# A gated cross-attention and feed-forward block, unrolled with one written order of steps per engine, its input transposed by VectorE

### Which function is being tuned?

```python
def reference(x, ctx, mask, g_xattn, g_ffn, rms_scale, q_w, kv_w, out_w, W1, b1, W2, b2):
    xn, mn = rmsnorm(layernorm(x), rms_scale), rmsnorm(ctx, rms_scale)
    q = rope(einsum('BTD,NDH->BTNH', xn, q_w), S + arange(T)) * 64 ** -0.5
    k, v = einsum('BSD,cKDH->cBSKH', mn, kv_w); k = rope(k, arange(S))
    probs = softmax(where(mask, q @ k, MASK_FILL))
    x = x + tanh(g_xattn) * einsum('BTNH,NHD->BTD', probs @ v, out_w)
    h = gelu(layernorm(x) @ ternary(W1).T + b1)       # 256 -> 1024
    return x + tanh(g_ffn) * (h @ ternary(W2).T + b2) # 1024 -> 256
```

### What was edited?

The loop is gone: every engine's whole run is written out as a list of calls (`q(g, t)`, `scores(g, t)`, `ffn_in(g, c)`, ...), each with its waits. In the list the steps of several groups are mixed, and feed-forward products of group g stand among the attention steps of groups g+1 and g+2.

- `x` is loaded twice: as rows, for the residual and the statistics, and as 32x32 blocks (pieces of 128 B), whose transpose by VectorE gives `xT`. The mean of the layer norm goes into the query weights (`centre_wq`), and 1/std into a rotation table per group (`rope_table`).
- Probabilities take 160 columns a head, the last six zero, so five chunks of 128 without a packed tail; `strip` holds the values between zeros, from which `vw` of a chunk is made with the heads that it meets.
- Keys and values are made per batch (`ctx_T`, `kv`, `k_T`, `v_T`, `vw`), for later batches within the run.
- The low part of the transposed input moves to GpSimd (for the first group it stays on VectorE). Three buffers replace two for `x` and `x1`.

The diff, cut to its core:

```diff
+    x_blocks = x.rearrange("b (h a r) (k q c) -> (b h) q r k a c", h=2, r=BLK, k=KD, c=BLK)
...
         # sync queue
+            load_ctx(0)
...
+            sp.dma_start(wq_raw, wq.rearrange("(k p) n -> p k n", p=P)).then_inc(wq_in, 16)
...
+            load_x(0)
...  (rq_tab, w1, w2)
+            load_x(1)
+            load_blocks(1)          # waits for both transposes of group 0
+            load_ctx(1)
+            load_x(2)
+            load_blocks(2)
...
         # gpsimd
-                    main, tail = prob[t][:, :, 0:P], prob[t][:, :, P:S]
-                    pool.tensor_tensor(main, main, inv.to_broadcast([P, H, P]), ALU.mult)
-                    pool.tensor_tensor(prob_tail[:, t, :, 0:TAIL], tail, inv.to_broadcast([P, H, TAIL]),
-                                       ALU.mult).then_inc(prob_done, 1)
+                pool.tensor_tensor(prob[t][:], prob[t][:], inv.to_broadcast([P, H, SP]), ALU.mult).then_inc(prob_done, 1)
+            def x_lo(g, k):
+                pool.wait_ge(xT_hi_set, KD * g + k + 1)
...
+                pool.tensor_tensor(xT_lo[:, k, :], xT[:, k, :], xT_hi[:, k, :], ALU.subtract).then_inc(xT_lo_set, 1)
...
         # scalar
+            def load_weights():
+                for q in range(NT):
+                    act.dma_start(z_sb[BLK * q:BLK * (q + 1)].rearrange("p k (a c) -> p k a c", c=BLK),
+                                  x_blocks[0][q]).then_inc(z_in, 16)
+                act.dma_start(ident_sb[:], ident).then_inc(ident_in, 16)
...
+            load_weights(); ctx_squares(0); gates_tanh(); wo_high(); x_hi(0, 0); sum_weights(0); ctx_squares(2)
+            x_hi(0, 1); sum_weights(1); kk_high(0); vw_high(0, 0); q_hi(0, 0); x_hi(1, 0); q_hi(0, 1); x_hi(1, 1)
...
         # vector
-                for t in range(NT):
-                    dve.tensor_scalar(xn[:, t, :], x_sb[p][:, t, :], mv1[:, t, 0:1], r1[:, t:t + 1],
-                                      ALU.subtract, ALU.mult).then_inc(xn_done, 1)
+            def x_transpose(g, k):
+                dve.wait_ge(z_in, 16 * NT * (g + 1))
...
+                dve.transpose(xT[:, k, :], z_sb[:, k, :]).then_inc(xT_set, 1)
...
+            set_up(); ctx_copy(0); scale_wkv(); mask_to_bias(); scale_wq(); bn_first(0); k_rope(0); x_transpose(0, 0)
+            v_split(0); x_transpose(0, 1); k_add(0); x_lo_first(0); stats1(0); split_wo(); centre_wq(); x_lo_first(1)
...
         # tensor
+            keep_warm(20)
+            ctx_T(0); kv(0); v_T(0); wq_mean(); keep_warm(0); ctx_T(2); totals(); q(0, 0); q(0, 1); k_T(0); vw(0, 0)
+            q_T(0, 0); q(0, 2); q_T(0, 1); q(0, 3); scores(0, 0); vw(0, 1); q_T(0, 2); kv(2); scores(0, 1); vw(0, 2)
...
+            q(5, 2); p_T(4, 3); ffn_in(3, 3); ffn_in(3, 4); q_T(5, 0); attend(4, 2); ffn_in(3, 5); q(5, 3)
+            ffn_in(3, 6); q_T(5, 1); scores(5, 0); ffn_in(3, 7); attend(4, 3); q_T(5, 2); ffn_out(3, 0); scores(5, 1)
...
```

More of the change, by code:

```diff
@@ L100, in flamingo_block @@
         r1 = sb("r1", [P, NT])
[L101 to L104, removed]
+        rq_now = [sb(f"rq_now{p}", [P, NT, 3, HALF]) for p in range(2)]
+        q_cos = [sb(f"q_cos{t}", [P, D]) for t in range(NT)]
         q_sin = [sb(f"q_sin{j}", [P, D]) for j in range(2)]
@@ L118, in flamingo_block @@
         mr2 = sb("mr2", [P, NT])
+        x1n = sb("x1n", [P, NT, D])
         x1nT_hi = sb("x1nT_hi", [P, KD, GT], F32R)
         x1nT_lo = sb("x1nT_lo", [P, KD, GT], F32R)
[L122 to L126, removed]
         h_all = sb("h_all", [P, 4 * GT])
@@ L130, in flamingo_block @@
         hT_lo = sb("hT_lo", [P, NF, GT], F32R)
[L133 to L167, removed]
+        w_raw = [h_all[:, :], x1_all[:, NT * D:]]
+        w_abs = hT_hi[:].rearrange("p c t -> p (c t)")[:, 0:KD * F]
+        PIECE = GT
+        PIECES = KD * F // PIECE
+        w_low = [hT_lo[:, n, :] for n in range(2 * PIECES)]
+        wq_raw = x1_all[:, 0:KD * H * C].rearrange("p (k n) -> p k n", k=KD)
+        wq_s = x1_all[:, KD * H * C:2 * KD * H * C].rearrange("p (k n) -> p k n", k=KD)
+        wo_raw = x1n[:]
         def psum(name):
@@ L223, in present @@
[L223 to L234, removed]
@@ new lines, in flamingo_block @@
+        ctx_in = [sem("ctx_in0"), sem("ctx_in1")]
+        x_in = [sem(f"x_in{p}") for p in range(3)]
+        out_done = [sem(f"out_done{p}") for p in range(3)]
+        ctx_zeroed, ones_set, half_set, pads_set, gate_set, mask_set, b2_set = (
+            sem(n) for n in ("ctx_zeroed", "ones_set", "half_set", "pads_set", "gate_set", "mask_set", "b2_set"))
+        scale1_set, wkv_set, wq_scaled, wq_centred, wq_hi_set, wq_set, wo_hi_set, wo_set = (
+            sem(n) for n in ("scale1_set", "wkv_set", "wq_scaled", "wq_centred", "wq_hi_set", "wq_set", "wo_hi_set",
+                             "wo_set"))
@@ L335, in _, with load_ctx @@
-            loop(sp, step)
-            for p in range(2):
-                sp.wait_ge(out_done[p], 16 * B)
-                sp.wait_ge(last_out_done[p], 16 * B)
+            def load_ctx(b):
+                j = b % 2
+                if b >= 2:
+                    sp.wait_ge(ctxT_filled, b - 1)
+                    sp.wait_ge(ctx_squared, 2 * b - 2)
+                sp.dma_start(ctx_sb[j][:, 0, :], ctx_main[b]).then_inc(ctx_in[j], 16)
+                if b < 2:
+                    sp.wait_ge(ctx_zeroed, b + 1)
+                sp.dma_start(ctx_sb[j][0:TAIL, 1, :], ctx_tail[b]).then_inc(ctx_in[j], 16)
@@ new lines, in store @@
+            def store(g):
+                for first in (0, 2):
+                    if g == LAST and first:
+                        sp.wait_ge(t_done, len(T_TURNS) + 2)
+                    elif g == LAST:
+                        sp.wait_ge(m_done, len(M_TURNS) + 2)
+                    else:
+                        sp.wait_ge(m_done, m_turn("y", g, first + 1) + 1)
+                    sp.dma_start(out_g[g][:, first:first + 2], x1[g % 3][:, first:first + 2]).then_inc(
+                        out_done[g % 3], 16)
@@ L341, in _ @@
+            load_x(1)
[3 more added lines that the diff above has]
+            load_blocks(2)
+            load_ctx(2)
+            load_ctx(3)
+            load_x(3)
+            load_blocks(3)
+            for g in range(NG):
+                if g + 4 < NG:
+                    load_x(g + 4)
+                    load_blocks(g + 4)
+                store(g)
+            for p in range(3):
+                sp.wait_ge(out_done[p], 32 * len(range(p, NG, 3)))
         @block.gpsimd
@@ new lines, in gates_tanh, with ctx_squares @@
+            def gates_tanh():
+                act.wait_ge(half_set, 1)
+                act.wait_ge(gate_in, 16)
+                nc.scalar.activation(gate[:], gate_raw[:], ACT.Tanh).then_inc(gate_set, 1)
+            def ctx_squares(g):
+                b, j = g // 2, g // 2 % 2
+                act.wait_ge(ctx_in[j], 32 * (b // 2 + 1))
+                if b >= 2:
+                    act.wait_ge(ctx_ms_set, b - 1)
+                for t in range(2):
+                    if 2 * b + t:
+                        act.wait_ge(ctx_squared, 2 * b + t)
+                    nc.scalar.activation(ctx_junk[:], ctx_sb[j][:, t, :], ACT.Square,
+                                         accum_out=ctx_ss[j][:, t:t + 1]).then_inc(ctx_squared, 1)
@@ new lines, in warm_exp, with warm_gelu, exps @@
+            def warm_exp():
+                nc.scalar.activation(warm[:, 0:1], neghalf[:, 0:1], ACT.Exp)
+            def warm_gelu():
+                nc.scalar.activation(warm[:, 1:2], neghalf[:, 0:1], ACT.Gelu)
+            def exps(g, t):
+                for h in range(H):
+                    act.wait_ge(s_masked, H * (NT * g + t) + h + 1)
+                    e = nc.scalar.activation(prob[t][:, h, 0:S], s_neg[t % 2][:, h, :], ACT.Exp,
+                                             bias=s_min[t % 2][:, h:h + 1], scale=-1.0, accum_out=p_sum[:, t, h:h + 1])
+                e.then_inc(exp_done, 1)
@@ new lines, in gelu @@
+            def gelu(g, c):
+                n = NF * g + c
+                act.wait_ge(h_filled, n + 1)
+                if n == 0:
+                    act.wait_ge(b1_in, 16)
+                if n >= 4:
+                    act.wait_ge(h_split, n - 3)
+                if g:
+                    act.wait_ge(y_filled, NT * g)
+                for dst in (h_act[c % 4], hT_hi[:, c, :]):
+                    e = nc.scalar.activation(dst, ps_h[c % 2][:], ACT.Gelu, bias=b1_sb[:, c:c + 1])
+                e.then_inc(h_gelu, 1)
@@ L708, in _ @@
-            dve.wait_ge(rope_in, 32)
-            rope(0, 0, 0)
-            dve.wait_ge(kk_hi_set, 4)
-            for half in range(2):
-                rows = slice(C * half, C * (half + 1))
-                for (dst, src), (hi, _) in zip(kk_parts(kk_lo, rows, S * half), kk_parts(kk_hi, rows, S * half)):
-                    dve.tensor_tensor(dst, src, hi, ALU.subtract).then_inc(kk_set, 1)
-            dve.wait_ge(mask_in, 16)
```

(196 more changed lines are left out.)

1322 lines of the change are left out of this document (534 added, 788 removed).

### What does the profiler show before the change?

The page is one execution under the profiler, slowest core; times in us unless marked ns, Lnnn a source line. Parts: engine busy times, 40 slices in busy tenths (PEclk is TensorE's granted clock), DMA queues, the critical chain, the costliest instruction groups (busy, mean ns, idle before and its releaser), DMA issues.

```text
span 350.0 us, 6845 instructions
## 1 busy us (share of the span) xinstructions
PE 313.3 (90%) x2171; PEld 288.6 (82%) x2171; DVE 276.2 (79%) x855; ACT 235.6 (67%) x595; POOL 129.7 (37%) x151
## 2 busy tenths in 40 slices
PE   8498787669799979997999979997999799999996
PEld 8387666558699969996899969996999689988976
DVE  0668799988978897889797989889798978857443
ACT  0246963299666986599658965697569865896392
POOL 7232399335313450337033612344135504350300
PEclk9789999999899989999899989998999989999999
DMA  6943000100001100110011001010011000100101
GB/s 129 274 129 121 1 2 0 63 0 3 0 2 61 61 2 0 63 61 2 0 60 45 15 0 58 11 51 0 0 63 62 1 0 3 60 2 0 47 16 62
DMA packets 12982, 13.35 MB, mean 38 GB/s; under 512 B 1780, under 2 KB 12396, under 8 KB 12956
## 3 DMA queue, kind: packets, MB, share of 16 engines
q1 hardware_dynamic: 11004, 11.52, 10.3%
q10 hardware_dynamic: 1824, 1.30, 1.5%
q0 software_dynamic: 128, 0.21, 0.7%
HBM read 8.83 MB, written 4.19 MB: 37 GB/s over the span
## 4 chain that ended last, share of the span: by engine, by line
PE 42%; DVE 18%; issue 18%; POOL 12%; ACT 6%; DMA 2%; SPq 0%; POOLq 0%; DVEq 0%; ACTq 0%
PE ps_h L919 14%; PE ps_m L919 11%; PE ps_m L1096 6%; DVE xn L647 5%; POOL prob L405 4%; PE ps_t L927 3%; POOL r L367 3%; POOL q_cos L376 3%; PE ps_s L919 3%; DVE pT_lo L652 2%; DMA w_raw<-in_ctx_tail 2%; DVE w_tern L745 1%; ACT prob L527 1%; PE ps_t L1049 1%; DVE vw_lo L728 1%
## 5 line engine op out<-in xcount | busy, mean ns | idle before, releaser
L376 POOL TENSOR_TENSOR q_cos<-q_cos,q_sin 128x256 f32<-128x256 f32 x32 | 25.9, 808 | 133.7 <-DVE q_sin L704 133.7
L919 PE MATMUL ps_h<-x1nT_hi,w_tern 128*128 128x512 f32 x128 | 58.2, 454 | 0.9 <-ACT hT_hi L556 0.9
L1096 PE MATMUL ps_m<-w_tern,hT_hi 128*128 128x256 f32 x224 | 56.8, 292 | 0.1
L919 PE MATMUL ps_h<-x1nT_lo,w_tern 128*128 128x512 f32 x128 | 54.9, 429 | 0.0
L1096 PE MATMUL ps_m<-w_tern,hT_lo 128*128 128x256 f32 x224 | 54.6, 282 | 0.0
L556 ACT ACTIVATE h_all<-ps_h,b_sb 128x512 f32<-128x512 f32 x64 | 44.1, 689 | 13.1 <-PE ps_h L919 11.6
L527 ACT ACTIVATE prob<-s_neg,s_min 128x154 f32<-128x154 f32 x128 | 52.3, 412 | 0.5 <-DVE s_min L765 0.4
L818 DVE TENSOR_TENSOR hT_lo<-h_all,hT_hi 128x512 fp32r<-128x512 f32 x64 | 41.7, 681 | 6.5 <-ACT hT_hi L556 6.5
L919 PE MATMUL ps_m<-vw_hi,pT_hi 128*128 128x256 f32 (+1 forms) x160 | 46.4, 290 | 0.3 <-DVE pT_lo L652 0.3
L405 POOL TENSOR_TENSOR prob<-prob,p_inv 128x512 f32<-128x512 f32 x32 | 33.4, 1043 | 31.8 <-DVE p_inv L769 31.8
L919 PE MATMUL ps_m<-vw_hi,pT_lo 128*128 128x256 f32 (+1 forms) x160 | 44.6, 279 | 0.0
(11 more groups left out here) (132 smaller groups left out, 830.3 us busy)
## 6 DMA issues: line engine op xcount, KB each, us to landing
x_sb<-in_x SPq DMA_DIRECT2D x8, 512.0 KB, 3.4
out_x<-x_both SPq DMA_DIRECT2D x8, 384.0 KB, 2.5
h_all<-in_w1t SPq DMA_DIRECT2D x1, 1024.0 KB, 16.5
w_raw<-in_w2t SPq DMA_DIRECT2D x1, 1024.0 KB, 5.2
out_x<-x_both SPq DMA_DIRECT2D x8, 128.0 KB, 1.7
w_raw<-in_ctx_main SPq DMA_DIRECT2D x1, 512.0 KB
wo_raw<-in_wo ACTq DMA_DIRECT2D x2, 256.0 KB, 11.1
x_both<-in_wq ACTq DMA_DIRECT2D x1, 256.0 KB, 10.9
```

Source lines behind the costliest of these rows:

```text
L376: pool.tensor_tensor(q[:], q[:], q_sin[t % 2][:], ALU.add).then_inc(q_roped, 1)
L919: m = pe.matmul(dst, lhs, rhs, start=(n == 0), stop=(n == len(pairs) - 1))
L1096: m = pe.matmul(dst, a[:, c, P * t:P * (t + 1)], w[:, c, :], start=(c == 0 and a is hT_hi), stop=(c == NF - 1 and a is hT_lo))
```

### What were the times without the change?

| what | value |
|---|---|
| time, median of 3 runs | 350.89 us (350.82 to 352.86) |
| span of the profiled execution | 350.0 us |
| TensorE matmul busy | 313.3 us (90%), 2171 instructions |
| VectorE busy | 276.2 us (79%), 855 instructions |
| ScalarE busy | 235.6 us (67%), 595 instructions |
| GpSimd busy | 129.7 us (37%), 151 instructions |
| the chain that ended last | PE 42%, DVE 18%, issue 18%, POOL 12%, ACT 6%, DMA 2% |
| first query product in that chain | starts at 28.07 us |
| `keep_warm` matmuls on TensorE | 94, 14.6 us |

### What was expected?

The prediction took TensorE to bound the kernel (37.95 of 40 us busy in the steady stretch). From 350.9 us it took 6 (work), 7 and 5 (idle) and 2 (clock), and added 7 (start): 338 us, range 322 to 354.

### What happened to the run time?

Faster: a run takes 3.8% less time than it did.

The kernel after takes 338.2 us (337.76 to 338.23) against 351.88 us for the kernel before in the same comparison; the ratio is 0.9619, with a 95% interval of 0.958 to 0.966. Its profiled execution has a span of 335.9 us.

A forecast was written before the change was run, and what follows sets the result against it.

The forecast's parts named there:

- TensorE's work falls by 6 us: On TensorE: 64 input transposes removed (9.9 us), some 25 small ones for keys and values added (about 3.9 us).
- 2 us come from a higher clock: On TensorE: a higher granted clock, 0.96 in the steady stretch before, saves about 2 us.
- Idle time gives 12 us back: On TensorE: half the early idle (7 us, 40 to 100 us) and half of about 10 us over the steady 200 us (5 us).
- The step that failed: For TensorE's idle time: lighter VectorE, earlier feed-forward parts and interleaved single steps return 7 us early and 5 us in steady stretch.
- VectorE gets lighter by some 10%: On VectorE: 29.2 us of normalising at 971 ns a row removed, 16 block transposes added; some 10% lighter.
- The longer start costs 7 us: Before the first query product: small-piece loads, with identity and second batch's context queued behind earlier loads, cost 7 us.
- the mechanism named: At the start: identity queues behind first input's pieces; second group's and second batch's context loads stand ahead of the first query.
- The packet price: Input loads: about 46 ns for each 128 B piece, 4,096 pieces, some 12 us a group by estimate.
- Block transposes take 0.6 us: On VectorE: 16 block transposes replace the normalisation, estimated at 0.6 us each.

### Why the size was right, and its reason only in part

**The main cause.** The steady stretch gained because VectorE's normalisation no longer holds up TensorE; the early stretch gained by the rewrite, and the start lost 8.0 us. In the kernel before, VectorE's normalisation of the next input ran while GpSimd added the bias b2: the instructions, 400 ns at best, took up to 2470 ns, and behind them TensorE waited 14.1 us in seven waits, after six of which it ran at the lower clock. The change takes the normalisation off VectorE, and its remaining transposes wait for nothing. Two runs of the old kernel, in its old order, show what this is worth in the steady stretch: without the normalisation it took 330.9 us, and with only the bias addition moved to another place on GpSimd 331.6 us (ratio 0.952, 0.940 to 0.964). In both, TensorE was busy for over 199 of the 200 us from 100 us on, against 189.6, and from the third group on the first score products of successive groups started 33.6 to 33.9 us apart there, against 37.4. In the kernel after the last five groups follow each other by 33.6 to 35.1 us, so in the steady stretch it does no better than the old order without the collision.

Not all of the change's gain is of this kind. From the first query product to the end it gained 22.1 us, about as much as the old kernel gained without the normalisation, but elsewhere. Ahead of 100 us TensorE's idle time fell from 15.8 to 5.3 us, while it was still 12.6 us in the old kernel without the normalisation and 14.0 us with the bias addition moved; so most of this part came with the rewrite (its order, or keys and values made per batch), and no run tells which. Behind 100 us, where those two runs leave little idle time, the change brought in a new wait of 5.1 us. The start, 8.0 us longer, leaves 338.2 us.

The Trainium skill, "SBUF — State Buffer", section "Who interferes with whom", says that VectorE in a 2-port mode, as `tensor_scalar` may run, and GpSimd share a port pair, and whoever comes second is blocked for the whole instruction. The trace agrees in the 400 and 2470 ns beside an addition of 2.4 us; no run here shows the port itself.

**What the prediction put, point by point.**

- *TensorE's work falls by 6 us, and 2 us come from a higher clock.* Busy time from the first query product on fell by 7.4 us, work and clock together. The clock came back at the stops: behind six of them the feed-forward matmuls took 0.63 to 0.78 us instead of 0.39 for some 3 us, and with no such stop the granted clock in the old kernel rose from 0.96 to 1.00. But the kernel after has slow stretches of its own: its clock is 0.52 from the first query product to 39.4 us, 0.50 from 49.5 to 56.3 us, and 0.66 on average from 110 to 115 us, behind its new wait. That makes some 14 us at the lower level after against some 20 before, where a matmul takes nearly twice as long; so by estimate some 3 of the 7.4 us are clock and some 4 are work. And less work did not always save time: in the old order, leaving out the transposes in addition to the normalisation saved nothing (331.2 against 330.9 us).
- *Idle time gives 12 us back.* It gave 14.6 us; 7 us were expected back from 40 to 100 us, where 8.8 came (14.1 to 5.3 us), and 5 us later, where 4.2 came. The step that failed is the reason: it named the interleaving, feed-forward parts that start earlier and a VectorE lighter by 10%. Only the first group's feed-forward part starts earlier, 41 us behind the group's first score product instead of 48; those of the second and third group start later, 60 and 63 us behind it instead of 52 and 50. The old, coarse order fills TensorE as well once two instructions no longer meet, so no interleaving is needed for the steady stretch. For the early stretch the interleaving may be the reason; this was not tried by itself.
- *VectorE gets lighter by some 10%.* Its total fell by 8% (276.2 to 254.3 us), but its sum was not the point: in the old kernel with the bias moved it was still 264.0 us. What counted was one place, where a mean of 971 ns for an instruction that takes 400 elsewhere already told of the collision; the prediction quoted that mean and took it for load. The lighter VectorE does count in the new order: with the normalising instructions put back into the kernel after it took 346.0 us, 7.8 us more, for 10.1 us of VectorE time, half of it ahead of 100 us. By the profiled executions TensorE idled for 3.0 us more from the first query product on, and was busy for 5.2 us longer with as many matmuls, at a lower granted clock (0.89 instead of 0.92 up to 100 us).
- *The longer start costs 7 us.* It cost 8.0 us, by the mechanism named: the identity landed at 17.3 us behind the first blocks, and the second batch's context at about 32 us behind the second group's. The context is what held the first query product: with the normalising instructions put back into the kernel after, the identity happened to land by 14.0 us, and the product still started at 36.2 us. With both loads moved ahead the first query product started at 29.9 us, but the time fell by only 3.8 us to 334.4. The packet price was mis-sized: 46 ns were taken for each 128 B piece, from a queue whose packets held 0.7 KB on average (1.30 MB in 1,824). The first queue's share went from 10.3% of a 350.0 us span to 20.9% of one of 335.9 us, which is (0.209 x 335.9 - 0.103 x 350.0) x 16 / 32,320 = 17 ns for each added packet. The time lies in waiting behind earlier loads and issues more than in the transfer: it took 3.6 us to issue the four loads of the fifth group.
- *Block transposes take 0.6 us.* They took 0.70 us each, 16 of them.
- *Not foreseen:* the load of the fifth group's blocks stands on the sync queue behind a load that waits for a row buffer; VectorE stopped for it for 6.5 us and TensorE for 5.1, at 106 to 111.5 us, and about half of TensorE's remaining idle time after 100 us (10.0 us) is that one wait.

So the errors nearly cancelled: a gain of 22.1 us instead of 20 from the first query product on, a start 8.0 us longer instead of 7, and a reason that fails for the steady stretch. That 338 us meets the measured 338.2 so closely is luck. What the written order alone is worth, with the old input path and no collision, was not tried.

### What carries over to other kernels?

Before a kernel is reordered or rewritten, look for one instruction whose mean is far above its minimum, and look in the timeline at what GpSimd runs beside it: here one moved instruction gained about as much as the whole rewrite (331.6 against 338.2 us; ratios 0.952 and 0.962, with intervals that overlap). When an input is loaded in small pieces, put what everything waits for (an identity, the next context) ahead of them on the queue, and never behind a load that itself waits for a buffer. A rewrite's gain should be counted from the first useful product on and its start by itself, since they may have opposite signs.

### What did the runs show of the hardware?

- VectorE and GpSimd hold each other up, and the one that starts later waits: the normalisation, whose operands lie in SBUF, took 400 to 2470 ns. After the change the split of the feed-forward activations, with both operands in SBUF, took 657 to 2893 ns with a median of 691, in all 53.0 us for 64 of them, while before it never took more than 692, in all 41.7 us. So the change moved some collisions elsewhere. In the kernel before, it was GpSimd's rope addition that came second there: 0.74 us by the median, and 1.12 us where it began during such a split.
- A stop of TensorE can cost more than itself: six stops of 2.05 to 2.20 us in the kernel before were each followed by some 3.4 us at the lower of the two clock levels (1.2 instead of 2.4 GHz), in which matmuls of 512 columns took 0.63 to 0.78 us instead of 0.39. Not every stop did this: behind one of 1.47 us at 54 us and one of 2.6 us at 79 us the granted clock stayed at 1.00.
- A load of 128 KB in 128 B pieces is cheap to move (17 ns of one of the 16 DMA engines for each added packet) and slow to issue: the four loads of a group kept the sync queue for 2.7 to 3.8 us.
